# First mixer: the second token half's preparation moved from the front into the steps

## What was changed

The first half is prepared alone: `prep0` on ScalarE no longer waits for the load of the parameters before its first tap, and VectorE convolves the first half, finishes its `u`, and only then convolves the second. Of the second half only `u` and the projection `xdbl0(1)` stay in front. Its rows, its softplus and `du` are made during the first half's 16 steps: pieces on ScalarE after steps 1, 6, 7 and 8, pieces on GpSimd after steps 1, 7, 8, 10, 11 and 12, and the projection `dtp0(1)` on TensorE after the second pair of steps. The B split, the max and the w pieces of the second half move from VectorE to GpSimd. The gate's ScalarE work is spread over steps 2 to 5, and its product on GpSimd goes in two halves after steps 13 and 15. These 16 steps are written out on ScalarE and GpSimd instead of looped.

```diff
...
+        xdbl_bank, dtp_bank = (4, 2), ((6, 7), (3, 2))
...
                 pe.wait_ge(s_ctx, 16)
                 mark(project_in(0, 1), "xin0_1")
                 pe.wait_ge(s_in[1], 48)
...
+                xdbl0(0)
+                dtp0(0)
+                xdbl0(1)
+            def xdbl0(h):
+                pe.wait_ge(dve_s.sem, DVE[f"u0_{h}"])
+                for d in range(ND):
+                    ins = pe.matmul(ps[:, xdbl_bank[h], :], xpr[:, 0, d, :], u[:, d, h * HALF:(h + 1) * HALF],
+                                    start=(d == 0), stop=(d == ND - 1))
+                mark(ins, f"xdbl0_{h}")
+            def dtp0(h):
+                pe.wait_ge(act_s.sem, AC[f"bc0_{h}"])
+                for d in range(ND):
+                    ins = pe.matmul(ps[:, dtp_bank[h][d], :], dtp_w[:, 0, d * P:(d + 1) * P],
+                                    dtlo[0:DR, h * HALF:(h + 1) * HALF], start=True, stop=True)
+                mark(ins, f"dtp0_{h}")
...
+            def y_init(h):
+                pe.wait_ge(dve_s.sem, DVE["consts"])
+                for d in range(ND):
+                    ins = pe.matmul(ps[:, 2 * h + d, :], diagD[:, d, :],
+                                    u[:, d, h * HALF:(h + 1) * HALF], start=True, stop=True)
+                mark(ins, f"y_init{h}")
             def mixer0():
-                pe.wait_ge(dve_s.sem, DVE["bc0_1"])
+                pe.wait_ge(s_in[2], 32)
...
+                y_init(0)
                 for h in range(2):
                     base = h * NS
-                    with pe.Fori(1, NS // RING) as j:
...
+                    def pair(j):
                         for q in range(RING):
                             rep(h, j * RING + q, q, base + j * RING + q)
                             ysum(h, q, base + j * RING + q - RING)
+                    if h == 0:
+                        pair(1)
+                        pair(2)
+                        dtp0(1)
+                    with pe.Fori(1 if h else 3, NS // RING) as j:
+                        pair(j)
+                    if h == 0:
+                        pe.wait_ge(act_s.sem, AC["v0_1"])
+                        y_init(1)
                     for q in range(RING):
                         if h == 0:
+                            if q == 0:
+                                pe.wait_ge(pool_s.sem, POOL["bc0_1"])
                             rep(1, q, q, NS + q)
                         elif q == RING - 1:
                             turn_y(0, 0)
...
+                act.wait_ge(s_in[1], 48)
+                mark(act.activation(negA[:, 0, :, :], alog[:, 0, :, :], ACT.Exp), "negA")
+                tanh_u0(0)
+                take_xdbl0(0)
+                tanh_u0(1)
+                abs0_first()
+                exp0(0)
+                ln0(0)
+            def tanh_u0(h):
+                t = halves[h]
+                act.wait_ge(dve_s.sem, DVE[f"conv0_{h}"])
+                mark(act.activation(t0[:, :, t], u[:, :, t], ACT.Tanh), f"th_u0_{h}")
+            def take_xdbl0(h):
+                t = halves[h]
+                act.wait_ge(pe_s.sem, PE[f"xdbl0_{h}"])
+                act.activation(dtlo[:, t], ps[0:64, xdbl_bank[h], :], ACT.Copy)
+                if h:
+                    act.activation(t1[64:P, 0, t], ps[64:P, xdbl_bank[h], :], ACT.Copy)
+                mark(act.activation(bc3[:, t], ps[:, xdbl_bank[h], :], ACT.Copy), f"bc0_{h}")
+            def abs0_first():
+                act.wait_ge(pe_s.sem, PE["dtp0_0"])
+                for d in range(ND):
+                    ins = act.activation(t1[:, d, halves[0]], ps[:, dtp_bank[0][d], :], ACT.Abs, bias=par[:, 0, d, 5:6])
+                mark(ins, "abs0_0")
+            def abs0_second():
+                act.wait_ge(pe_s.sem, PE["dtp0_1"])
+                for d in range(ND):
+                    ins = act.activation(delta[:, d, halves[1]], ps[:, dtp_bank[1][d], :], ACT.Identity, bias=par[:, 0, d, 5:6])
+                mark(ins, "v0_1")
+                act.wait_ge(act_s.sem, AC["v0_1"])
+                act.wait_ge(pool_s.sem, POOL["bcs0_1"])
+                mark(act.activation(t1[:, :, halves[1]], delta[:, :, halves[1]], ACT.Abs), "abs0_1")
+            def exp0(h):
+                t = halves[h]
+                act.wait_ge(act_s.sem, AC[f"abs0_{h}"])
+                mark(act.activation(t0[:, :, t], t1[:, :, t], ACT.Exp, scale=-1.0), f"e0_{h}")
+            def ln0(h):
+                t = halves[h]
+                act.wait_ge(act_s.sem, AC[f"e0_{h}"])
+                mark(act.activation(t1[:, :, t], t0[:, :, t], ACT.Ln, bias=1.0), f"ln0_{h}")
...
+                    if isinstance(S, int) and S + 2 == NS:
+                        act.wait_ge(s_c0d[1], 16)
...
+            def gate_norm0(tiles):
+                for j in tiles:
+                    ins = act.activation(z0[:, j % 2, (j // 2) * L:(j // 2 + 1) * L], xs[:, j, :], ACT.Identity,
+                                         scale=rstd[:, j:j + 1], bias=nbias[:, j:j + 1])
+                if tiles[-1] == TT - 1:
...
+            def gate_tanh0():
+                act.wait_ge(act_s.sem, AC["zh0"])
+                mark(act.activation(gate_th[:, :, :], z0[:, :, :], ACT.Tanh), "zth0")
+            def gate_one0():
+                act.wait_ge(act_s.sem, AC["zth0"])
+                mark(act.activation(gate_th[:, :, :], gate_th[:, :, :], ACT.Identity, bias=1.0), "zg0")
             def mixer0():
-                for q in range(CR):
-                    step0(0, q, q)
-                    gate0_parts(q - 1)
-                with act.Fori(1, NS // CR) as j:
-                    for q in range(CR):
-                        step0(0, j * CR + q, q)
+                beside = {1: (take_xdbl0, 1), 2: (gate_norm0, range(0, 4)), 3: (gate_norm0, range(4, 8)), 4: (gate_tanh0,),
+                          5: (gate_one0,), 6: (abs0_second,), 7: (exp0, 1), 8: (ln0, 1)}
+                for n in range(NS):
+                    step0(0, n, n % CR)
+                    if n in beside:
+                        beside[n][0](*beside[n][1:])
...
             mark(act.activation(negA[:, 1, :, :], alog[:, 1, :, :], ACT.Exp), "negA1")
-            for h in range(2):
-                act.wait_ge(s_c0d[h], 16)
...
-            rstd_of("zstat0")
-            for h in range(2):
+            def c_rows(h):
                 pool.wait_ge(act_s.sem, AC[f"bc0_{h}"])
                 pool.dma_start(c0d[h * NS:(h + 1) * NS, :], dtlo[48:64, h * HALF:(h + 1) * HALF]).then_inc(s_c0d[h], 16)
+            c_rows(0)
+            rstd_of("zstat0")
             t = slice(HALF, TOK)
...
+            def split_bc0():
+                c_rows(1)
+                pool.wait_ge(hc_done, 2 + RING)
+                pool.tensor_tensor(du[64:P, 0, t], t1[64:P, 0, t], bc3[64:P, t], ALU.subtract).then_inc(pool_s.sem, 1)
+                pool.wait_ge(pool_s.sem, POOL["bcs0_1"])
+                pool.tensor_copy(bc3[64:P, t], du[64:P, 0, t]).then_inc(pool_s.sem, 1)
+                pool.wait_ge(pool_s.sem, POOL["bch0_1"])
+                pool.tensor_tensor(bc3[96:P, t], du[96:P, 0, t], bc3[96:P, t], ALU.subtract).then_inc(pool_s.sem, 1)
+                pool.wait_ge(pool_s.sem, POOL["bc0_1"])
+            def max0():
+                pool.wait_ge(act_s.sem, AC["abs0_1"])
+                pool.tensor_scalar(delta[:, :, t], delta[:, :, t], 0.0, None, ALU.max).then_inc(pool_s.sem, 1)
+            def w0():
+                pool.wait_ge(act_s.sem, AC["e0_1"])
+                pool.wait_ge(pool_s.sem, POOL["bc0_1"])
+                pool.tensor_scalar(du[:, :, t], t0[:, :, t], 1.0, -1.0, ALU.add, ALU.add).then_inc(pool_s.sem, 1)
+                pool.wait_ge(pool_s.sem, POOL["wp0_1"])
+                pool.tensor_tensor(du[:, :, t], du[:, :, t], t0[:, :, t], ALU.subtract).then_inc(pool_s.sem, 1)
+            def l0():
+                pool.wait_ge(act_s.sem, AC["ln0_1"])
+                pool.wait_ge(pool_s.sem, POOL["w0_1"])
+                pool.tensor_tensor(t1[:, :, t], t1[:, :, t], du[:, :, t], ALU.subtract).then_inc(pool_s.sem, 1)
+            def delta0():
+                pool.wait_ge(pool_s.sem, POOL["l0_1"])
+                pool.tensor_tensor(delta[:, :, t], delta[:, :, t], t1[:, :, t], ALU.add).then_inc(pool_s.sem, 1)
+            def du0():
+                pool.wait_ge(pool_s.sem, POOL["delta0_1"])
+                pool.tensor_tensor(du[:, :, t], delta[:, :, t], u[:, :, t], ALU.mult).then_inc(pool_s.sem, 1)
+            def gate0(h):
+                at = slice(h * HALF, (h + 1) * HALF)
+                pool.wait_ge(act_s.sem, AC["zg0"])
+                pool.tensor_tensor(gate_th[:, :, at], gate_th[:, :, at], z0[:, :, at], ALU.mult).then_inc(pool_s.sem, 1)
...
-            for q in range(CR):
-                step0(0, q)
-            pool.wait_ge(act_s.sem, AC["zg0"])
-            pool.tensor_tensor(gate_th[:, :, :], gate_th[:, :, :], z0[:, :, :], ALU.mult).then_inc(pool_s.sem, 1)
-            with pool.Fori(1, STEPS // CR) as i:
```

(89 more changed lines are left out.)

## What the kernel has to compute

```python
x = jnp.einsum('bld,ed->bel', hidden_states, in_proj_w)
xc = causal_conv_4_taps(x, conv_w)
x = silu(xc + conv_b[None, :, None])
x_dbl = jnp.einsum('bdl,ed->bel', x, x_proj_w)
dt_low, Bm, Cm = jnp.split(x_dbl, [dt_rank, dt_rank + d_state], axis=1)
dt = jax.nn.softplus(jnp.einsum('brl,dr->bdl', dt_low, dt_proj_w) + dt_proj_b[None, :, None])
A = -jnp.exp(A_log)
# per token: state = state * exp(dt * A) + (dt * x) * B;  y = sum over states of state * C
y = (y + D[None, :, None] * x) * silu(z)      # z: the normed rows of the layer's input
```

## Baseline

| what | value |
|---|---|
| time, median of 3 | 710.16 us (709.41 to 711.66) |
| profiled execution | 709.73 us, span 707.9 us |
| VectorE busy | 504.9 us (71%) |
| GpSimd busy | 350.0 us (49%) |
| ScalarE busy | 276.6 us (39%) |
| TensorE matmul busy | 559.6 us (79%) |
| first mixer, first drive to the end of the last scan | 42.99 to 163.59 us |

### Profiler output for the unedited kernel

The page is one execution under the profiler, slowest core; times in us unless marked ns, Lnnn a source line. Parts: engine busy times, 40 slices in busy tenths (PEclk is TensorE's granted clock), DMA queues, the critical chain, the costliest instruction groups (busy, mean ns, idle before and its releaser), DMA issues.

```text
span 707.9 us, 9334 instructions
## 1 busy us (share of the span) xinstructions
PE 559.6 (79%) x2291; PEld 366.2 (52%) x2293; DVE 504.9 (71%) x640; ACT 276.6 (39%) x479; POOL 350.0 (49%) x206
## 2 busy tenths in 40 slices
PE   3536765564729989999999999995065999999996
PEld 1212222222514556666666666663063688888885
DVE  3998899998673368888888888226769466666665
ACT  2475333330113665555555555332120133333331
POOL 0158666663177307888898888671423012222220
PEclk8667999998659999999999999998556699999999
DMA  9999222210023386679766684454101001111001
GB/s 289 341 280 348 77 71 70 73 59 1 8 104 120 104 258 199 236 237 284 227 213 215 214 298 148 119 149 149 52 0 45 1 23 45 45 45 44 22 0 59
DMA packets 56015, 93.32 MB, mean 132 GB/s; under 512 B 6816, under 2 KB 34544, under 8 KB 55992
## 3 DMA queue, kind: packets, MB, share of 16 engines
q1 hardware_dynamic: 24216, 45.23, 19.5%
q10 hardware_dynamic: 28512, 39.20, 17.8%
q0 software_dynamic: 3264, 8.61, 3.9%
HBM read 68.69 MB, written 24.33 MB: 131 GB/s over the span
## 4 chain that ended last, share of the span: by engine, by line
PE 62%; DVE 24%; issue 4%; POOL 4%; DMA 3%; ACT 2%; SPq 1%; ACTq 1%; DVEq 0%; POOLq 0%
PE ps L472 20%; PE ps L568 19%; PE ps L506 11%; DVE hs L1196 8%; DVE ps L1192 4%; PE ps L497 3%; PE ps L487 2%; PE ps L384 1%; DVE u L1099 1%; POOL xd L1033 1%; PE ps L432 1%; PE ps L445 1%; PE ps L585 1%; POOL delta L1063 1%; DVE stats L1219 1%
## 5 line engine op out<-in xcount | busy, mean ns | idle before, releaser
L995 POOL TENSOR_TENSOR hC<-hs,Csb 128x1024 f32<-128x1024 f32 x64 | 151.9, 2374 | 90.1 <-DVE hs L1196 85.8
L472 PE MATMUL ps<-ug,xdT 128*128 x376 | 160.4, 550 | 3.1 <-ACT xdT L820 1.3
L1196 DVE TENSOR_TENSOR_SCAN hs<-dA,ps 128x1024 f32<-128x1024 f32 x64 | 146.3, 2286 | 4.7 <-DVE ps L1192 1.5
L735 ACT ACTIVATE dA<-delta,negA 128x510 f32<-128x510 f32 x128 | 84.7, 711 | 64.6 <-DVE hs L1196 58.6
L384 PE MATMUL ps<-hC,ident 128*128 128x512 f32 x128 | 68.0, 657 | 48.1 <-POOL hC L995 48.1
L1078 POOL TENSOR_TENSOR w_lo<-g1w,w_hi 128x768 fp32r<-128x768 f32 x16 | 29.7, 1858 | 128.1 <-ACT w_hi L926 128.1
L472 PEld LDWEIGHTS ps<-ug,xdT 128*128 128x128 f32 x376 | 67.5, 193 | 46.8 <-issue 45.2
L506 PE MATMUL ps<-dn,hT 112*128 x376 | 89.5, 381 | 2.2 <-ACT xdT L820 1.2
L1381 DVE SCALAR_TENSOR_TENSOR pg<-th,ps 128x448 f32<-128x448 f32 x47 | 29.1, 619 | 85.2 <-ACT th L812 84.9
L1052 POOL TENSOR_TENSOR y<-y,hC 128x1024 f32<-128x1024 f32 x32 | 75.4, 2356 | 2.5
L506 PEld LDWEIGHTS ps<-dn,hT 112*128 112x128 f32 x376 | 67.6, 190 | 10.8 <-issue 3.3
(11 more groups left out here) (204 smaller groups left out, 935.5 us busy)
## 6 DMA issues: line engine op xcount, KB each, us to landing
ug<-in_up0T SPq DMA_DIRECT2D x16, 896.0 KB, 5.0
Bsb<-bcd ACTq DMA_DIRECT2D x35, 256.0 KB, 4.1
Csb<-bcd ACTq DMA_DIRECT2D x34, 256.0 KB, 3.9
Csb<-c0d ACTq DMA_DIRECT2D x32, 256.0 KB, 3.2
dn<-in_down0T SPq DMA_DIRECT2D x16, 448.0 KB, 6.8
xd<-ysb SPq DMA_DIRECT2D x1, 6400.0 KB, 21.5
xd_sb<-xd ACTq DMA_DIRECT2D x50, 128.0 KB, 3.6
g1w<-in_grp SPq DMA_DIRECT2D x16, 384.0 KB, 3.1
```

Of the source, the lines that this page charges most:

```text
L472: ins = pe.matmul(ps[:, 2 + part, 0:H0], xdT[:, c % 2, kc, :], ug_flat[:, bass.ds(w * (KC * 2 * H0) + (kc * 2 + part) * H0, H0)], start=(k ...
L735: ins = act.activation(dA[:, q, d, :].rearrange("p (b l) -> p b l", b=2)[:, :, 1:L], delta[:, d, h * HALF:(h + 1) * HALF].rearrange("p (b ...
L995: return pool.tensor_tensor(hC[:, q, :, :], hs[:, q, :, :], Csb[:, c, :].unsqueeze(1).to_broadcast([P, ND, HALF]), ALU.mult)
L1196: return dve.tensor_tensor_scan(hs[:, q, :, :].rearrange("p a b -> p (a b)"), dA[:, q, :, :].rearrange("p a b -> p (a b)"), driven.rearran ...
```

## Timing with the edit

Run time went up by 0.58%.

The changed kernel takes 713.77 us (712.58 to 715.55), the kernel before 710.16 us beside it: a ratio of 1.0058, 95% interval 1.0041 to 1.0075, so 0.6% slower. The profiled execution took 712.58 us with a span of 710.7 us, against 707.9 us before.

The account below looks back on a forecast made before the run. VectorE was taken to pace the first mixer at 3.6 us a step, after a front preparing both halves. Front 4.7 us sooner less 2.2 us more stalls gave 2.5 us faster: 707.7 us, range 704.0 to 711.3.

Parts of the forecast that it names:

- The front, up to the first drive: Before the first mixer's steps: first drive at about 38 instead of 42.99, 4 to 6 us sooner, likeliest 4.7.
- The low clock that the prediction thought probable for the projections: In the front: the projections, made one at a time, will probably find TensorE at the low clock; no separate size given.
- the size of the stalls: First mixer's steps: seven steps lost 4.9 us before; 6 to 9 us expected after, likeliest 7.1, so 2.2 us more.
- The mechanism was the one named: First mixer's steps: GpSimd's moved work exceeds its slack; earlier, one 4.52 us operation idled TensorE and cost about 2.7 us.
- GpSimd's rate: Inside the steps: 2.3 us per 1024 elements, giving 16 to 18 us extra from step 7, about 4 after step 1.
- The other term: TensorE's second-half y start during the first half's steps: the prediction does not mention it and gives it no cost.
- the stages behind the mixer: After the first mixer: no term in the sum; the net counts only the front and the steps.
- The prediction's strongest other case: Steps 8 to 16: GpSimd's backlog stalls most scans, TensorE slow each time, 8 us more, time 713; slower overall 0.19.

## Afterwards

### Why the prediction was wrong

It said 707.7 us and faster; 713.77 us and slower came.

The front, up to the first drive, came out as forecast in the profile, and part of that is luck. It was to be 4 to 6 us sooner, likeliest 4.7; the profile has the first drive at 38.15 instead of 42.99, 4.8 us. But in five traces with this front it was at 38.0 to 38.2 twice, with the delta projection on TensorE at 1.98 us, and at 39.9 to 40.0 three times, with that projection at the low clock, 3.77 us. Against 42.4 to 43.0 in three traces of the kernel before, the more frequent kind gains 2.4 to 3.1 us, less than the forecast. The low clock that the prediction thought probable for the projections did come: the two that start from `u` took 3.7 to 3.8 us in all five traces.

The first step that failed is the size of the stalls. VectorE was to lose 7.1 us in the steps instead of 4.9, so 2.2 us more; it waits 9.7 us instead of 5.1 us, 4.6 us more. The mechanism was the one named: GpSimd's backlog holds the scan, TensorE idles meanwhile (4.99 us), makes the next sum slowly (3.78 us against 1.98) and holds the drive. Two terms of the sum were off. One is GpSimd's rate. All pieces were priced at 2.3 us for 1024 elements; the max took 2.80 us and the first w piece 3.64 us, and the extra work from step 7 on is 20.6 us instead of 16 to 18. The three pieces behind steps 7 and 8, 8.8 us, come before the 1.3 us that are free in each step can pay for them: the scan stood 3.77 us and a drive behind it 2.00 us. With those three pieces back on VectorE both stalls were gone from the trace. How much of them is the rate, and how much that the pieces stand in a row, was not tested. The other term was put at nothing: the second half's y start, 2.08 us of TensorE, stands ahead of the repeated row for the seventeenth drive, which waited 3.11 us. With that start moved to an earlier place, and the sum ahead of the row as slow (3.75 against 3.52 us), the drive waited 1.46 us, so about 1.65 us of the wait are the y start.

So in the profiles the mixer ends where it did before, with its first gate product at 163.40 against 163.50 us, and not 2.5 us sooner. That is its good case. In the two other traces of this mixer, with other edits only behind it, the last scan ended at 165.25 and 166.57 us; in three traces of the mixer before it ended between 163.03 and 163.59 us.

The second step that failed made most of the outcome: the stages behind the mixer were put at no change, without a reason. The main cause of the 0.6% is TensorE's clock there: the router's logits, 32 small matmuls, take 6.85 us at the lower of its two levels, against 3.91 us before with the clock back at full speed, and these 2.9 us are the whole difference of the two spans (2.8 us). The medians differ by 3.6 us; the remaining 0.8 us are not in these two profiles. Executions with a later mixer may be it, which was not shown. With seven matmuls in TensorE's idle time behind the mixer, in both kernels, the logits took 3.64 us in the kernel before and 4.03 us in the changed one, and the times were 708.51 and 708.24 us: equal in the median, so what made the changed kernel slower lies behind the mixer. With a delay of 2.3 us behind the mixer and nothing else, the two swapped: the kernel before went to 714.31 us with logits of 6.85 us, the changed one took 713.15 us with logits of 3.79 us. So the low clock is not bound to the changed mixer: either kernel was seen with fast and with slow logits, and in the kernel before a mere delay brought the slow ones. For the changed kernel this is weaker, because in that trace its mixer also ended 1.8 us later. 16 transposes stand ahead of the logits; TensorE idles 4.65 us ahead of them, they start at the low clock, and it rises before the logits or it does not. The time since the program's start and TensorE's own work do not settle it: both were the same within 0.2 us in the two profiles from 140 to 179 us, and still the granted clock from 172 to 174 us was 0.82 before and 0.50 after.

The Trainium skill, page "TensorE: Matmul & The Clock Gate", section "What's actually happening", states that what decides the clock runs freely and is not restarted by a kernel. The traces agree: the same projection in the same front took 1.98 us in one execution and 3.77 us in another.

What stays open: by chance alone both kernels should meet the low clock equally often, but all executions of the kernel before took 708.1 to 712.2 us, and all five of the changed one 712.6 us or more. Which of them had slow logits is known for the profiled ones alone. A kernel whose waits end at a rise of the clock may carry that moment with it to its later stages; no run here shows that. The two partial repairs (the three pieces back on VectorE, 709.49 us; the y start moved, 709.45 us; both beside 708.24 us) shortened single stalls in their traces and not the times, so what the steps' stalls are worth in the time was not shown apart.

The prediction's strongest other case named 713 us, and about that time came, but not in its way: it had 8 us more of stalls in the steps, where 4.6 us were measured, and no change of the logits. That its number was near is luck.

### What to carry to other kernels

Price work moved to GpSimd by a row of the same kind of operation, and lay it out step by step against the slack: here 1.3 us were free per step, with rings that hold two steps, so three pieces of 8.8 us close together stalled the chain. A gain ahead of a stage in which TensorE wakes from idle is not passed on one to one; look at the granted clock of the next stage too, and compare kernels once with TensorE kept busy there before judging a change by a few us. Filling that idle time with matmuls nobody reads was worth 1.7 us in the kernel before and 5.5 us in the changed one (713.77 to 708.24, in different series). They are no guarantee: with the second half's y start moved earlier as well, the logits took 5.18 us in the trace, because the clock fell while they ran.

### What the runs showed of the hardware

A delay of 2.3 us on VectorE cost 4.9 us in one kernel (709.41 to 714.31) and nothing that shows in another (713.77 to 713.15, in different series), by TensorE's clock some 7 us further on: the same matmuls took 6.85 us in the first and 3.79 us in the second.

TensorE's clock fell while the engine was at work: in the changed kernel with seven matmuls added behind the mixer and the y start moved, the granted clock was 1.00 from 176.5 to 178 us and 0.55 from 178 to 182 us, and the logits ran from 176.56 to 181.74.

GpSimd's one-input operations on 128x1024 f32 were slower than its two-input ones: 2.80 us with one operation and 3.64 us with two, against 2.34 us for a subtraction. All four traces that have these operations agree within 0.01 us.

VectorE's add of a constant, 0.68 us in the front, took 2.83 us when it met GpSimd's product: it started at 77.30, the product ran from 76.88 to 79.59, and it ended at 80.13. The Trainium skill, page "SBUF — State Buffer", section "Who interferes with whom", states that VectorE's two-port modes and GpSimd exclude each other for a whole instruction. The trace agrees: the add ended 0.54 us after the product did, less than the 0.68 us that it takes alone.
